# One transformer-like block on eight cores: weight loads, sums, roundings and clamps put at other places

## The diff under test

The order of `LOADS` is another, and with it the slots of the ring that follow from it. The places of the gate, up and down tiles in the order, the points at which sums, roundings and clamps are made, and the split between DVE and ACT are others. DVE sums 6, 10 and 4 tiles of gate, up and down by the new lists, where it was 10, 9 and 5; the last tile (in the new list of down, too) is summed in parts on both engines in both kernels. Down tiles 0 to 13 are rounded and clamped in pairs, at their even number: DVE rounds the pairs at 0, 2 and 4 and not those at 0, 2 and 8. The sum of the gate mean is moved from the point `max2` to `merged1`, the product of the up mean from `k7` to `q3`, and its taking from `tokens` to `rots`. No function is changed.

```diff
--- before.py
+++ after.py
@@ -42,7 +42,7 @@
 ULQ, ULV, UWO = ULK + 8, ULK + 16, ULK + 24
 UNITS = ULK + 32
 
-LOADS = [14, 0, 13, 12, 10, 5, 6, 2, 1, 3, 4, 15, 16, 11, 7, 22, 20, 9, 8, 28, 21, 23, 19, 18, 30, 17, 34, 29, 31, 24, 26, 25, 43, 38, 36, 39, 35, 27, 37, 46, 33, 32, 40, 47, 44, 41, 42, 45, 52, 49, 48, 50, 51, 54, 53, 55, 57, 56, 58, 66, 61, 67, 62, 59, 63, 60, 64, 68, 65, 70, 69]
+LOADS = [12, 0, 13, 1, 3, 10, 2, 8, 14, 4, 5, 23, 6, 7, 15, 9, 21, 11, 20, 16, 22, 17, 28, 18, 19, 31, 29, 30, 24, 34, 25, 26, 37, 40, 27, 36, 42, 38, 35, 32, 39, 33, 45, 43, 44, 41, 46, 49, 47, 48, 50, 51, 52, 64, 53, 54, 55, 56, 57, 58, 60, 68, 62, 59, 61, 65, 70, 63, 67, 69, 66]
 
 R, RL, RX = 11, 8, 4
 
@@ -82,22 +82,22 @@
 UP_ROOMS = [8 * n for n in FREED] + [204, 212, 160, 168]
 DOWN_ROOMS = [UP_ROOMS[n] for n in FREED] + [128, 136, 144, 152]
 
-GATE_BEFORE = [16, 19, 19, 19, 19, 21, 23, 26, 27, 27, 27, 28, 28, 29, 29, 30]
-UP_BEFORE = [38, 38, 39, 39, 39, 42, 43, 43, 43, 43, 43, 45, 45, 46, 48, 48]
-DOWN_BEFORE = [66, 69, 70, 71, 71, 71, 71, 71, 71, 71, 71, 71, 71, 71, 71, 71]
-
-ACT_SUMS = {'keys02': 1, 'exp1': 2, 'keys12': 4, 'keys13': 15, 'scores2': 16, 'exp2': 17, 'keys21': 18, 'keys23': 25, 'own': 29, 'lkT': 31, 'lqT': 32, 'vtok': 33, 'ssq': 37, 'squared0': 40, 'gated1': 41, 'gated3': 42, 'hidden': 44}
-ACT_ROUNDS = {'exp1': 1, 'keys11': 2, 'scores2': 7, 'keys20': 12, 'keys22': 14, 'scores3': 16, 'exp3': 17, 'own': 22, 'lkT': 27, 'lqT': 28, 'residual': 30, 'gated1': 32, 'squared1': 35, 'gated2': 36}
-DVE_SUMS = {'max0': 1, 'keys00': 5, 'keys01': 6, 'keys03': 7, 'merged0': 8, 'scores1': 9, 'keys10': 10, 'keys11': 11, 'keys13': 13, 'merged1': 14, 'keys20': 17, 'max3': 18, 'tokens': 19, 'qrot': 21, 'oT': 22, 'products': 38, 'hidden1': 40, 'hidden2': 41, 'hqb': 44, 'hqT': 45}
-DVE_TERNS = {'max2': 5, 'pt2': 6, 'keys20': 7, 'keys22': 9, 'keys23': 11, 'merged2': 14, 'scores3': 15, 'max3': 16, 'tokens': 17, 'krot': 20, 'qrot': 24, 'asb': 28, 'oT': 30, 'products': 31, 'hidden0': 32, 'hqT': 35}
-MEAN_SUM = {'max2': 0, 'tokens': 1, 'hqb': 2}
-MEAN_TAKE = {'max2': 0, 'tokens': 1, 'hqT': 2}
-MEAN_MATMUL = {'weights20': 0, 'k7': 1, 'thq': 2}
+GATE_BEFORE = [15, 17, 17, 18, 20, 21, 21, 22, 27, 27, 27, 27, 28, 28, 28, 29]
+UP_BEFORE = [38, 38, 39, 39, 40, 42, 42, 42, 42, 43, 43, 43, 43, 49, 49, 49]
+DOWN_BEFORE = [66, 68, 71, 71, 71, 71, 71, 71, 71, 71, 71, 71, 71, 71, 71, 71]
+
+ACT_SUMS = {'scores0': 2, 'keys02': 4, 'keys03': 7, 'scores1': 9, 'keys10': 11, 'keys11': 12, 'keys13': 13, 'scores3': 17, 'exp3': 28, 'lqT': 29, 'vtok': 32, 'residual': 37, 'tokens': 38, 'gated0': 39, 'gated1': 40, 'gated2': 42, 'gated3': 43, 'squared3': 44}
+ACT_ROUNDS = {'keys00': 1, 'scores2': 3, 'exp2': 7, 'keys21': 9, 'scores3': 19, 'own': 23, 'lkT': 24, 'lqT': 34, 'gated1': 35}
+DVE_SUMS = {'scores0': 1, 'keys00': 2, 'keys02': 3, 'merged0': 10, 'merged1': 11, 'keys21': 14, 'context': 19, 'lkT': 20, 'qrot': 21, 'vtok': 31, 'oT': 38, 'hidden0': 40, 'hidden1': 42, 'hidden2': 44, 'hqT': 45}
+DVE_TERNS = {'max2': 4, 'pt2': 6, 'keys20': 7, 'keys21': 8, 'keys22': 9, 'keys23': 12, 'merged2': 16, 'krot': 17, 'qrot': 24, 'asb': 26, 'oT': 29, 'products': 32, 'hqT': 34}
+MEAN_SUM = {'merged1': 0, 'tokens': 1, 'hqb': 2}
+MEAN_TAKE = {'max2': 0, 'rots': 1, 'hqT': 2}
+MEAN_MATMUL = {'weights20': 0, 'q3': 1, 'thq': 2}
 MEAN_BANK = (6, 3, 0)
 MEAN_BLOCK = min(int(point[-2]) for point in MEAN_MATMUL if MEAN_MATMUL[point] == 0)
 
-ROUNDED_ON_DVE = ((0, 1, 3, 7, 8, 11, 12, 13, 14), (0, 4, 8, 10, 12, 13, 14, 15), (0, 2, 7, 8, 13, 14))
-SUMMED_ON_DVE = ((0, 1, 5, 6, 8, 9, 10, 11, 12, 13), (0, 1, 3, 5, 8, 11, 13, 14, 15), (5, 6, 10, 13, 14))
+ROUNDED_ON_DVE = ((0, 3, 5, 7, 9, 11, 12, 13, 15), (0, 1, 2, 4, 6, 10, 14, 15), (0, 2, 3, 4, 5, 7, 9, 11, 13, 14))
+SUMMED_ON_DVE = ((1, 3, 4, 13, 14, 15), (0, 1, 4, 7, 8, 10, 12, 13, 14, 15), (8, 12, 14, 15))
 
 
 def dma_order():
```

## The program it belongs to

```python
x = x + cross_attention(layernorm(x), ctx)          # Wq, Wk, Wv; keys and values are ctx and 128 new rows
x = x + rms_norm(lightning_attn(layernorm(x))) @ Wo # Wk, Wq, Wv, Wo
# feed-forward: w_gate and w_up are 4096 x 1024, w_down is 1024 x 4096, all float32
def weight_quant(w):
    s = 1.0 / clip(mean(abs(w)), 1e-5)              # one scale for the whole matrix
    return clip(round(w * s), -1, 1) / s
h = silu(bit_linear(xn, w_gate)) * bit_linear(xn, w_up)
x = x + bit_linear(rms_norm(h), w_down)             # bit_linear rounds its input to 8 bits also
```

## Baseline

| What | Value |
|---|---|
| Time, median of 3 runs | 311.56 us (310.47 to 311.83) |
| Profiled execution, its own time | 310.16 us |
| Its span, slowest core (core 1) | 308.3 us |
| Spans of the 8 cores | 301.1 to 308.3 us |
| PE busy | 228.8 us (74%) |
| DVE busy | 196.8 us (64%) |
| ACT busy | 126.6 us (41%) |
| Read from HBM by the core | 89.34 MB, 291 GB/s over the span |

### Profiler output for the unedited kernel

The page is one execution under the profiler, slowest core; times in us unless marked ns, Lnnn a source line. Parts: engine busy times, 40 slices in busy tenths (PEclk is TensorE's granted clock), DMA queues, the critical chain, the costliest instruction groups (busy, mean ns, idle before and its releaser), DMA issues. The chain is left out here.

```text
span 308.1 us, 2384 instructions; the slowest of 8 cores (301.1 to 308.3 us)
## 1 busy us (share of the span) xinstructions
PE 228.8 (74%) x844; PEld 108.6 (35%) x844; DVE 196.8 (64%) x224; ACT 126.6 (41%) x150; POOL 8.1 (3%) x17
## 2 busy tenths in 40 slices
PE   0369999699967966578892989679999779821283
PEld 0344444364433422234331434214644134421130
DVE  4020114445284869286998369999784587979994
ACT  1010131010026749064226047188234435775991
POOL 1000000000000000000000010000002210000000
PEclk9997999979979997589996699999989768975579
DMA  7998999999999996889999989999999999993001
GB/s 174 317 327 236 322 337 345 337 345 311 348 332 334 321 329 228 326 264 317 333 332 344 338 324 274 327 322 340 342 303 334 341 316 332 337 377 152 0 0 34
DMA packets 18045, 89.75 MB, mean 291 GB/s; under 512 B 2025, under 2 KB 2153, under 8 KB 12018
## 3 DMA queue, kind: packets, MB, share of 16 engines
q1 hardware_dynamic: 17648, 88.74, 86.3%
q10 hardware_dynamic: 386, 0.87, 0.9%
HBM read 89.34 MB, written 0.26 MB: 291 GB/s over the span
## 5 line engine op out<-in xcount | busy, mean ns | idle before, releaser
L944 PE MATMUL ps<-ring,xT 128*128 128x512 f32 x152 | 74.9, 645 | 10.5 <-DMA ring<-wx 9.6
L628 DVE TENSOR_REDUCE scalars<-ffn_raw 128x1 f32<-128x2048 f32 x20 | 45.0, 2277 | 9.6 <-DMA ffn_raw<-wf 9.6
L944 PEld LDWEIGHTS ps<-ring,xT 128*128 128x128 f32 x152 | 30.1, 205 | 49.4 <-issue 33.6
L671 DVE TENSOR_SCALAR tern<-w 128x2048 fp8e4<-128x2048 int16 (+1 forms) x34 | 39.7, 1193 | 1.7 <-ACT w L482 1.0
L482 ACT ACTIVATE w<-ffn_raw,scalars 128x2048 int16<-128x2048 f32 x16 | 31.0, 1992 | 9.3 <-DVE scalars L651 9.3
L964 PE MATMUL ps<-ident,ring 128*128 128x128 f32 x120 | 18.3, 305 | 20.5 <-DMA ring<-ctx 20.5
L499 ACT COPY keysT<-ps 128x512 f32<-128x512 f32 x15 | 8.8, 586 | 60.2 <-PE ps L964 60.2
L714 DVE COPY keysT<-ps 128x512 f32<-128x512 f32 x15 | 10.4, 690 | 36.2 <-PE ps L964 36.1
L462 ACT ACTIVATE junk<-ffn_raw 128x2048 fp8e4<-128x2048 f32 x13 | 24.8, 1911 | 15.8 <-DMA ffn_raw<-wf 15.4
L989 PE MATMUL ps<-keysT,qT 128*128 128x512 f32 x64 | 28.3, 595 | 2.0 <-issue 2.0
L1007 PE MATMUL ps<-ring,pT 128*128 128x512 f32 x48 | 27.0, 692 | 0.0
(11 more groups left out here) (163 smaller groups left out, 210.8 us busy)
## 6 DMA issues: line engine op xcount, KB each, us to landing
ffn_raw<-wf SPq DMA_DIRECT2D x33, 1024.0 KB, 10.4
ring<-wl SPq DMA_DIRECT2D x32, 512.0 KB, 9.7
ffn_pair<-wf SPq DMA_DIRECT2D x14, 1024.0 KB, 13.2
ring<-wx SPq DMA_DIRECT2D x24, 512.0 KB, 10.4
ring<-ctx SPq DMA_DIRECT2D x15, 512.0 KB, 9.4
ffn_raw<-wf SPq DMA_DIRECT2D x2, 512.0 KB, 15.6
x<-x_in SPq DMA_DIRECT2D x1, 512.0 KB, 4.6
sc<-mask SPq DMA_DIRECT2D x1, 512.0 KB, 8.2
```

The lines of the kernel that those rows point to most:

```text
L628: nc.vector.tensor_reduce(absacc[:, f:f + 1], raw[f], AX.X, ALU.add, apply_absolute_value=True).then_inc(abs_dve, 1)
L671: nc.vector.tensor_scalar(to, w16_of(r), -1.0, 1.0, ALU.max, ALU.min, **clamp).then_inc(ternary, width(r))
L944: ins = nc.tensor.matmul(ps[:, b + h, :], lhs[:, c, :], ring[SLOT[units[c]]][:, 512 * h:512 * h + 512], start=(c == 0), stop=(stop and c = ...
```

## Timing with the edit

Run time went down by 1.4%.

The changed kernel takes 306.94 us (median of 11 runs, 304.81 to 308.09) where the kernel before, run beside it 11 times, takes 311.56 us (308.77 to 314.48). The ratio is 0.9864, with a 95% interval of 0.983 to 0.9899, so 3.1 to 5.3 us are gained, 4.2 us by the ratio, where 2.2 us were forecast. All ratios here compare only runs in which no half of the chip was slowed (lower granted clock, longer time), while the medians beside them are over all runs, so a ratio can differ a little from the quotient of two medians. The profiled execution took 308.09 us and is the slowest of the 11, and that of before took 310.16 us and is one of the faster. So this pair of traces shows only 2.1 us of the gain.

A forecast was written before the change was run, and what follows sets the result against it. The stream of loads, then a fixed tail, was taken to bound the kernel. From 311.56 us, 1.0 us (queue) and 1.7 us (tail) were taken off and 0.5 us (up stage) added: 309.4 us, range 305.0 to 314.5 us.

The forecast's parts named there:

- The queue between 112 and 128 us: Loads from 112 to 128 us: an earlier gate mean fills half of the 2.1 us the queue leaves unused, saving 1.0 us.
- The tail: After the hidden values are rounded: VectorE has two whole sums instead of three before the last mean, saving 1.7 us.
- The up stage: Up clamps before the down loads: fewer are made after the keys' rotation and the first down load waits, costing 0.5 us.
- The stream term: Loads from 112 to 128 us: gate roundings and clamps begin earlier, so the queue runs dry less, saving 1.0 us.

## Afterwards

### Why the prediction was right, and where its terms missed

**The main cause.** Most of the gain comes from the order of the one queue as a whole: the order of the 71 units and the places of the 48 tiles between them. With this order alone the kernel before took 0.990 of its time (0.9834 to 0.9965); with only the old order put back in the changed kernel, 0.9995 (0.995 to 1.004); the whole change took 0.9864 (0.983 to 0.9899). These two trials ran on one chip: with the new order and the old sums the last load landed at 281.8 us in the mean of the cores, with the old order and the new sums at 283.8 us. Most of the lead is made between 112 and 165 us (323 against 296 GB/s, DMA share 0.985 against 0.927); by 165 us it is 1.8 MB per core, about 5.4 us at 335 GB/s, and about 1.05 MB of it is lost again by 195 us. In the first pair of traces, taken before and after the whole change, little of such a lead is left at the end (last landings at 279.1 and 278.8 us; the traced execution of the changed kernel was the slowest of its 11), so the order's effect rests on these trials and not on that pair. The changed kernel itself, on another chip, moved 320 GB/s between 112 and 165 us.

How the order works is shown by its halves. SyncE issues strictly in its order and stops at the first transfer whose room is not free; what stands behind waits with it. With only the order of the units changed, five tiles stood behind one unit that waited 15.0 us for its slot, the DMA share on that core fell to 0.49, and the kernel was 1.8% slower; in the changed kernel four tiles stand ahead of that unit and the share is 1.00. With only the places of the tiles changed it took 333.66 instead of 318.19 us. So the two lists are one design, and half of it is worse than none. A queue that is issued further ahead is not by itself the cause. The median time from issue to landing did grow, from 9.4 to 14.1 us for a context tile and from 10.4 to 16.6 us for a feed-forward tile, but with the old order put back a feed-forward tile still had 16.5 us (a context tile 10.2 us), and nothing was gained. The Trainium skill, in "DMA: Bandwidth & Descriptors", section "Rules for kernel authors", says to issue a DMA early and wait for its semaphore late. The traces agree only in part: what counted was which transfer stood in front, and with one queue that decides how early the others go.

**What bounds the kernel: right.** I said that the stream of loads bounds it and a fixed tail follows. From the start of the last mean to the end of the span it is 24.2 to 24.9 us on every core before and after the change, and the kernel's time moves with the last landing: with the old order put back in the changed kernel the landings were in the mean at 283.8 us and the time was 316.15 us; the changed kernel on a chip of like speed had them at 280.7 us and took 310.7 us.

**The queue between 112 and 128 us, 1.0 us to gain: one of its two causes wrong, and the gain not seen in the first pair of traces.** I expected the earlier gate mean to fill half of this dry stretch, and the mean to be earlier because its sum was moved one point forward and the gate tiles come in a little sooner. In the first pair the mean does come earlier (108.0 to 110.5 us on the eight cores, from 109.7 to 113.9 us), but the rate there fell from 284 to 275 GB/s in the mean of the cores. In the repeat of the changed kernel on another chip it was 292 GB/s (DMA share 0.94). The moved point brings neither by itself, and the order brings both: with the new order and the old points the mean came at 111.2 us (mean of the cores) and the rate was 297 GB/s, with the moved points and the old order on the same chip it came at 114.6 us and the rate was 261 GB/s. The order, of which I had counted only the gate tiles, acts before this stretch too. By 112 us the changed kernel is ahead by 0.67 MB per core (36.48 against 35.81 MB, 2.0 us at 335 GB/s), most of it from 24 to 40 us, where the rate is 341 instead of 309 GB/s. TensorE starts at 7.0 us instead of 13.7 us, since the first context tile now lands first. That start alone, with the later order as before, made the kernel 1.4% slower.

**The tail, 1.7 us: right in size, its cause only in part.** On the slowest core of the kernel before the last mean began 2.5 us after the last landing, on that of the changed kernel 0.8 us after. In this pair of traces that is most of the slowest core's gain (2.3 us of span), and the loads of the two cores end at 281.4 and 280.8 us. I credited the new split, two whole sums on VectorE instead of three. But with the third sum given back to VectorE seven of eight cores still began 0.7 to 0.9 us after the last landing, and the changed kernel took 311.51 instead of 310.7 us, within the intervals. What counts is how long before the last landing the hidden values are ready. Four cores of the kernel before had 6.8 to 7.8 us and trailed by 1.6 to 2.5 us, the others had 8.9 us or more and did not. In the changed kernel seven of eight have 8.7 us or more. The split covers the rest: its eighth core had 6.6 us and began 1.0 us after the last landing, and with the old order put back a core with 7.1 us began 0.8 us after it. I had read one core and taken its trailing for all: cores 0, 2, 6 and 7 of the kernel before had nothing to gain there. The split must also move with its points: alone, in the kernel before, it cost 1.1%, as ScalarE then made two more sums inside the hidden stage; undone alone, it cost the changed kernel 12.23 us of waiting on VectorE for a tile that had not landed, and the time went to 1.0266 of that before.

**The up stage, 0.5 us lost: seen once, and a larger loss beside it not forecast.** I took 0.5 us for up clamps that come later and hold back the down loads. Between 200 and 240 us SyncE's longest wait for a clamp did grow, to 6.6 us on the two cores looked at (5.7 and 4.4 us on two of the kernel before), and from 210 to 240 us the mean rate fell from 331 to 315 GB/s, 0.48 MB or about 1.4 us. In the repeat on another chip the rate there was 326 GB/s, so this loss is not shown to belong to the change. A larger one stands ahead of it and does. From 165 to 195 us the cores loaded 8.9 MB in the mean where it was 9.7 MB, about 2.4 us less at 335 GB/s, and in the repeat 9.0 MB. The trace of the changed kernel suggests a chain (timeline, slowest core, 166 to 178 us):
```profile
168.75 1.91 ACT L462 ACTIVATE junk<-ffn_raw 128x2048 fp8e4<-128x2048 f32 x1 [4.28 <-DMA ffn_raw<-wf]
170.66 0.56 ACT L492 COPY xT<-ps 128x512 f32<-128x512 f32 x1
...
171.28 6.28 PE L944 MATMUL ps<-ring,xT 128*128 128x512 f32 x8 [5.14 <-ACT xT L492]
```
A sum that the change placed before `take_tokens` on ScalarE waits 4.28 us for its tile; the copy of the normed tokens comes after it, so TensorE waits 5.14 us, uses no unit, and SyncE gets no ring slot (14.6 us in its longest wait there). The chain is real and stands on all eight cores (4.7 to 5.8 us of TensorE's wait), but it does not explain the loss. With the new order alone TensorE waits 0.2 us for this copy on every core, and still only 8.7 MB were loaded in this stretch (289 GB/s); with the old order and the moved sums it was 9.7 MB. So the loss comes with the order, and what in the order makes it stays open.

**The spread of the cores: not in the prediction.** The time is that of the slowest of eight. On one chip the changed kernel brought the mean core from 310.3 to 306.0 us and the slowest from 315.2 to 308.5 us, so 2.4 of 6.7 us came from the cores lying closer together. A part of this is the tail: in the first pair of traces the slowest core trailed by 1.1 us more than the mean core before (2.5 against 1.4 us), and by nothing more after. As an estimate, the mean core's 4.3 us are 0.5 us of tail (1.37 - 0.84 us, the first pair's trailing) and 3.8 us of an earlier end of the loads.

**How far it was luck.** The tail term was right in size for the cores that end last, which is what the time is made of, though its cause was only in part the one given. The stream term, 1.0 us, was about a quarter of the 3.8 us estimated from the repeat, and was put down to the gate mean alone, where the order of the whole queue makes the gain. The 309.4 us forecast lay 2.5 us above the 306.94 us measured, inside a wide range that also held the time before; that it held without a term for the order of the units was partly luck.

What stays open: why the rate from 24 to 40 us is lower with the old start (309 against 341 GB/s) at nearly the same DMA share (0.985 against 1.00), what makes the loss from 165 to 195 us, and how much of the last 0.4% the sums and roundings bring, as the intervals of the order alone and of the whole change overlap.

### What to carry to other kernels

With one in-order queue, look at each transfer that must wait for room and ask which transfers behind it could have gone. A long median time from issue to landing is no proof of a good order: 16.5 us went with no gain here and 16.6 us with the whole of it. Change the order of two interleaved streams together, and move a unit of work between engines only with its point in the program: an engine that meets a tile before it has landed passes its wait on to all that follows (12.23 us on VectorE here). Before a loss is put down to a chain seen in one trace, look whether a kernel without the chain has the loss too. Read the cores that end last and those that end first before a gain seen on one is put into a sum, and take the spread of the cores as a cost of its own.

### What the runs showed of the hardware

The mean granted clock of TensorE fell with the change, from between 0.878 and 0.905 on the cores of the profiled execution before to between 0.828 and 0.875 after; much of the fall lies from 24 to 90 us (0.94 to 0.98 before, 0.86 to 0.93 after), where TensorE had begun 6.7 us earlier and was busy for more of the time (0.93 against 0.90), and from 165 to 195 us (0.93 before and 0.80 after in the mean of the cores), where it was busy for less (0.70 against 0.87). TensorE's busy time on the slowest core rose from 228.8 to 237.0 us for the same 844 instructions. The kernel became faster all the same, as it waits for its loads.

A DMA share near 1.0 did not mean one rate: from 24 to 40 us the cores moved 306 GB/s in the mean with the old order in the changed kernel (share 0.994), and 332 GB/s with the new order in the kernel before, on the same chip (share 0.992).
